# Query and key parts turned by transposing transfers in a two-layer attention and expert kernel

## The chip, the cores and the metric

The kernel runs on one core of a Trainium2 chip. The time is device time from start to end of one execution, in microseconds (us); three executions of the kernel before gave 651.77, 655.46 and 656.43 us, median 655.46 us. The core has TensorE for matrix products (PE in the rows; PEld is its weight load), VectorE (DVE), ScalarE (ACT), GpSimd (POOL) and SyncE (SP, which here only issues transfers). Each runs its own instructions strictly in the order written and waits at semaphores for the others.

## The reference

For 4 sequences of 1024 tokens with 128 features: two attention layers (16 query heads of 8 features on 4 key/value heads; the first causal over all earlier tokens, the second over a window of 32), a layer norm, then one shared and 8 routed experts, of which each token takes 2, and a second layer norm. Cut to what matters here:

```python
x = hidden
x = x + global_latent_attn(rmsnorm(x, norm1_w), ...)   # causal
x = x + local_gqa_attn(rmsnorm(x, norm2_w), ...)       # window of 32
# inside both: q, k = rope(q), rope(k);  q, k = qk_norm(q), qk_norm(k)
#   scores = einsum('bhqd,bhkd->bhqk', q, k) / sqrt(8);  softmax;  einsum with v;  @ wo
x = _layernorm(hidden + x)
x = _layernorm(x + shared_expert(x) + routed_experts(x))
```

## The kernel before

**Tiles and chunks.** The tokens lie in 32 tiles of 128 (8 to a sequence). Queries, keys and values of a layer are prepared in chunks of 4 tiles, named (layer, sequence, first tile); the first four tiles of all are three small chunks of 1, 1 and 2 tiles. There are 18 chunks: 3 small ones, 7 large ones of layer 0 and 8 of layer 1, in the order of `CHUNK_ORDER`.

**Preparing a chunk** is a row of short stages on all engines: squares and their sum, normalise and turn the tokens, project, rotate (`rotate`), square and sum by head, normalise by head, and then the stages that the change touches. `split_heads` (DVE, L1114 and L1116) writes each normalised float32 value as two half-precision parts, the rounded value and the rest, into the buffer `pairs`. `pair_parts` (POOL, L804 and L807) copies the parts a second time, the two parts of the keys crossed over, so that one half-precision product of 32 rows holds all four part products of a head. `turn_parts` (PE, L1300 for keys, L1305 for queries) turns the pairs by 128x128 transposes into PSUM (4 of keys and 16 of queries for a large chunk, the queries in two halves), and `move_parts` (DVE, L1128 for keys, L1131 for queries) copies them from PSUM to `ks` and `qs` (in layer 1 the keys first to `k_rows`, from where `spread_keys` on POOL, L824, spreads them into the block table `kd`). `send_values` issues 16 small transfers on SP for each chunk of layer 1 (L724).

**Attention.** A slot is 1024 columns of scores: PE makes them (`score`, L1370 for layer 0, L1362 for layer 1), ACT takes the exponential (L989), POOL cuts the diagonal ones (L875) or DVE multiplies by the band (L1175), and PE weighs the values with them (`weigh`, L1420 and L1414). There are 320 slots, 288 of layer 0 and 32 of layer 1. Two slots of scores fit in PSUM, so a score product waits for the exponential of two slots before.

**What sets the order.** Everything in the attention part is placed on whole or fractional steps from -40 to beyond 337: slots by `slot_order`, the stages of a chunk by the tables `PREPARE`, `PREPARE_LOCAL`, `PREPARE_SMALL` and `PREPARE_FIRST` (offset from the chunk's start step, stage). Each engine's stream is the list of its own stages in step order; steps are no times, they only set what stands behind what. At the steps of `CLEAR_ROWS_AT` SP issues eight transfers (L739) that fill the row buffer `x_rows` of the experts in HBM with blank rows, 2112 KB each. `WARM` names places where PE makes products of zeros (L1262) that nobody needs. The first score product of a chunk waits until all its parts are in place. The last chunk, (1,3,4), is prepared while PE, ACT and POOL do part of the shared expert's work (`fill_...` stages); then come its four slots.

**Experts.** After the attention part, from about 492 us, come the routed and the rest of the shared experts; the change touches none of that.

## Time and profile before

| | |
|---|---|
| three executions | 651.77, 655.46, 656.43 us |
| median | 655.46 us |
| profiled execution | span 654.1 us; no other time is listed for it |
| PE, DVE, ACT, POOL busy | 568.0, 472.5, 443.2, 373.8 us |
| PE, DVE, ACT, POOL as shares of the span | 87%, 72%, 68%, 57% |

The span runs from the first to the last instruction of the one profiled execution. It is 1.4 us below the median of the three timed ones and inside their spread of 4.7 us. Busy shares are averages over stages with different limits, so what bounds the work is read further below from the rows of single stretches.

### The profile page before, as it was taken

What the parts mean: (1) busy time and instruction counts of PE and PEld (TensorE: products, weight loads), DVE (VectorE), ACT (ScalarE), POOL (GpSimd) and SP (SyncE); (2) the same over time, 40 slices, a digit from 0 to 9 for tenths busy, and PEclk for the clock granted to TensorE, in tenths of its full rate; (3) what the DMA queues carried; (4) which work ended last, traced back from release to release, by engine and by line L of the source; (5) the groups of instructions that cost most, each with busy time, mean ns of one, the idle gap of its engine ahead of it and who ended that gap; (6) DMA issues with size and microseconds to landing.
All of it is one profiled execution on the core that took longest, in us unless ns stands there. A gap on an engine that the chain in (4) does not pass through costs nothing.

```text
span 654.1 us, 17223 instructions
## 1 busy us (share of the span) xinstructions
PE 568.0 (87%) x6461; PEld 329.7 (50%) x6461; DVE 472.5 (72%) x1271; ACT 443.2 (68%) x630; POOL 373.8 (57%) x428
## 2 busy tenths in 40 slices
PE   2587999999999898888999898799989999999961
PEld 1133233243444234343434343345779999999850
DVE  3647678768997579978669889468936758644984
ACT  3576888878878887668787665673557864366654
POOL 3458554745546444743163477753587765777571
PEclk9999999899999999999999998899999989999985
DMA  8445302990000000000000011110043141246334
GB/s 237 198 133 167 101 1 70 305 294 5 3 6 3 2 18 6 18 5 19 18 2 4 4 34 44 35 39 11 5 118 86 49 116 39 80 128 174 132 100 129
DMA packets 56545, 48.02 MB, mean 73 GB/s; under 512 B 27376, under 2 KB 53648, under 8 KB 55808
## 3 DMA queue, kind: packets, MB, share of 16 engines
q1 hardware_dynamic: 45408, 35.64, 19.3%
q0 software_dynamic: 4320, 8.99, 4.0%
q10 hardware_dynamic: 6736, 2.30, 1.4%
q8 instruction: 52, 0.85, 0.6%
q14 instruction: 29, 0.24, 0.1%
HBM read 35.30 MB, written 28.92 MB: 98 GB/s over the span
## 4 chain that ended last, share of the span: by engine, by line
PE 43%; DVE 26%; issue 10%; ACT 8%; POOL 8%; DMA 3%; SPq 1%; ACTq 0%; DVEq 0%; POOLq 0%
PE ps_v L1420 11%; PE ps_gu L1908 6%; ACT prob L989 6%; PE ps_s L1370 5%; PE ps_y L1939 4%; PE ps_v L1414 3%; PE ps_gu L1911 2%; PE ps_p L1289 2%; DVE marked L188 2%; DVE prob L1175 2%; DVE sums L1137 2%; POOL prob L875 2%; PE ps_p L1262 1%; DVE local_inverse L1159 1%; DMA chosen_y<-y_rows 1%
## 5 line engine op out<-in xcount | busy, mean ns | idle before, releaser
L989 ACT ACTIVATE prob<-ps_s 128x1024 f32<-128x1024 f32 x320 | 308.4, 1024 | 87.8 <-PE ps_s L1370 63.3
L1420 PE MATMUL ps_v<-prob,va 128*32 128x512 f32 x1152 | 154.6, 616 | 5.7 <-POOL prob L875 5.7
L1370 PE MATMUL ps_s<-qs,ks 32*128 32x512 f16 x576 | 99.7, 392 | 24.2 <-ACT prob L989 17.0
L1370 PEld LDWEIGHTS ps_s<-qs,ks 32*128 32x128 f16 x576 | 24.6, 91 | 135.0 <-ACT prob L989 95.2
L1663 POOL DMA_INDIRECT y_rows<-y,to_row x71 | 69.2, 975 | 25.3 <-issue 18.0
L875 POOL TENSOR_SCALAR_AFFINE_SELECT prob<-prob 128x1024 f32<-128x1024 f32 x64 | 68.7, 1093 | 21.0 <-ACT prob L989 20.7
L1908 PE MATMUL ps_gu<-rows_t,expert_weights 128*128 128x128 f32 x568 | 70.8, 279 | 0.3 <-ACT expert_weights L1723 0.3
L1908 PEld LDWEIGHTS ps_gu<-rows_t,expert_weights 128*128 128x128 f32 x568 | 67.7, 196 | 0.5 <-issue 0.5
L1700 ACT ACTIVATE gated<-ps_gu 128x512 f32<-128x512 f32 x46 | 27.3, 596 | 52.7 <-PE ps_gu L1908 34.8
L1939 PE MATMUL ps_y<-weights,hidden_t 128*128 (+1 forms) x364 | 50.6, 284 | 6.6 <-DVE hidden_t L1802 6.5
L1802 DVE TENSOR_TENSOR hidden_t<-ps_gu,gated 128x512 f32<-128x512 f32 x46 | 31.7, 689 | 33.2 <-ACT gated L1700 33.1
L804 POOL COPY pairs<-pairs 128x128 f16<-128x128 f16 (+2 forms) x36 | 10.5, 322 | 74.8 <-DVE pairs L1116 74.7
L1159 DVE RECIPROCAL local_inverse<-ps_v 128x128 f32<-128x128 f32 x30 | 28.6, 954 | 30.4 <-PE ps_v L1414 30.2
L1939 PEld LDWEIGHTS ps_y<-weights,hidden_t 128*128 128x128 f32 x364 | 46.3, 198 | 8.1 <-issue 4.3
L789 POOL TENSOR_TENSOR roped<-roped,tsin 128x640 f32<-128x640 f32 (+2 forms) x18 | 28.2, 1568 | 33.6 <-DVE tsin L1077 33.6
L1420 PEld LDWEIGHTS ps_v<-prob,va 128*32 128x32 f32 x1152 | 25.4, 110 | 39.0 <-issue 29.5
L1723 ACT ACTIVATE expert_weights<-weights 128x512 f32 x72 | 41.4, 628 | 2.1 <-issue 2.0
L910 POOL DMA_INDIRECT x_rows<-marked,index x34 | 35.9, 1057 | 9.3 <-issue 8.5
L1175 DVE TENSOR_TENSOR prob<-prob,band 128x1024 f32<-128x1024 f32 x28 | 36.2, 1294 | 1.4 <-ACT prob L989 1.4
L1137 DVE STREAM_TRANSPOSE sums<-ps_v 128x512 f32<-128x512 f32 x32 | 22.8, 713 | 19.9 <-PE ps_v L1420 19.9
L1262 PE MATMUL ps_p<-ident_half,zeros 128*128 128x512 f16 x132 | 35.0, 400 | 1.9 <-DVE qs L1131 1.6
L781 POOL TENSOR_TENSOR xn<-marked,rstd 128x512 f32<-128x512 f32 (+2 forms) x18 | 18.0, 998 | 32.0 <-DVE rstd L1032 32.0
(236 smaller groups left out, 1031.5 us busy)
## 6 DMA issues: line engine op xcount, KB each, us to landing
x_rows<-in_blank SPq DMA_DIRECT2D x8, 2112.0 KB, 13.2
rows<-x_rows SPq DMA_DIRECT2D x72, 66.0 KB
chosen_y<-y_rows SPq DMA_DIRECT2D x8, 512.0 KB, 5.1
weights<-in_weights SPq DMA_DIRECT2D x1, 3456.0 KB, 13.5
vd<-v_rows SPq DMA_DIRECT2D x128, 4.0 KB
out<-result ACTq DMA_DIRECT2D x8, 256.0 KB, 2.3
marked<-in_hidden SPq DMA_DIRECT2D x3, 512.0 KB, 5.7
r_in<-in_hidden SPq DMA_DIRECT2D x6, 256.0 KB, 2.8
```

Source lines behind the costliest of these rows:

```text
L875: pool.affine_select(out=probs_at(n, 0, SLOT_COLS), in_=probs_at(n, 0, SLOT_COLS), compare_op=ALU.is_ge, fill=0.0, base=0, pattern=[[0, SL ...
L910: pool.indirect_dma_start(st["x_rows"], bass.IndirectOffsetOnAxis(ap=st["index"][:, t, n:n + 1], axis=0), st["marked"][:, t, :], None).the ...
L989: act.activation(probs_at(n, 0, SLOT_COLS), scores_at(n, 0, SLOT_COLS), ACT.Exp, scale=HD ** -0.5 / GAIN ** 2).then_inc(exped, 1)
L1137: dve.transpose(sums[:].rearrange("p r b v -> p (r b v)"), sums_bank(q).rearrange("p r q -> p (r q)")).then_inc(sums_turned, 1)
L1175: dve.tensor_tensor(probs_at(n, 0, SLOT_COLS), probs_at(n, 0, SLOT_COLS), band[:], ALU.mult).then_inc(banded, 1)
L1262: pe.matmul(to, st["zeros"][:], ident_half[:].unsqueeze(1).to_broadcast([P, REP, P]), start=bank is not None, stop=bank is not None)
L1370: last = pe.matmul(scores_at(n, j * BANK, BANK).rearrange("p (r q) -> p r q", r=REP), ks[b % QUERY_BATCHES][rows, kt * P:(kt + 1) * P], qs ...
L1420: last = pe.matmul(bank[g * VW:(g + 1) * VW, :, :], va[b % VALUE_BATCHES][:, kt, g, :], probs_at(n + g // 2, g % 2 * BANK, BANK).rearrange ...
L1663: pool.indirect_dma_start(y_rows, bass.IndirectOffsetOnAxis(ap=to_row[:, m, t:t + 1], axis=0), y[m][:, t, :], None).then_inc(y_sent[sent_o ...
L1723: act.activation(expert_weights[m % 2][:, t, :], weights[:, bass.ds(e, 2 * FF)], ACT.Copy).then_inc(weights_copied, 1)
L1908: last = pe.matmul(to[:, t * P:(t + 1) * P], expert_weights[m % 2][:, t, f * P:(f + 1) * P], rows_t[m % 2][:, t, :], start=True, stop=True)
L1939: last = pe.matmul(y_to[:, t, :], hidden_t[n % 2][:, f, t, :], of, start=f == 0, stop=f == 1)
```

## The change

The turning of the parts moves, for the 15 large chunks, from PE (20 transposes) and DVE (3 copies out of PSUM) to two transposing transfers that SP issues, `land_parts`. For this the buffer `pairs` becomes `key_parts` and `query_parts`, `split_heads` makes four instructions of its two (keys first, then queries), `pair_parts` copies the keys before it waits for the queries' split, and `qs` and `ks` are laid out tile by tile, which is how the transfers write them. `split_heads` waits for the landing of the chunk before, `score` for the landing of its own chunk, `spread_keys` for the landing of the keys. The three small chunks keep PE and DVE, with the queries in one turn. The eight fills of `x_rows` move from the early steps to behind the parts of chunks 4 to 11 in `CHUNK_ORDER` (counted from 0). Two entries of `WARM` that stood before removed turns go (7 and 3 products).

```diff
-PREPARE = [..., (26.75, 'pair_parts'), (30, 'turn_parts', 2), (31, 'move_parts', 2), (32.5, 'turn_parts', 0), (33.5, 'move_parts', 0), (33.5, 'spread_keys'), (35.5, 'turn_parts', 1), (37.5, 'move_parts', 1)]
-PREPARE_LOCAL = [..., (24.0, 'pair_parts'), (28, 'turn_parts', 2), (29, 'move_parts', 2), (30.75, 'turn_parts', 0), (32, 'move_parts', 0), (32.0, 'spread_keys'), (36, 'turn_parts', 1), (37, 'move_parts', 1)]
+PREPARE = [..., (26.75, 'pair_parts'), (26.75, 'land_parts'), (32, 'spread_keys'), (33, 'parts_landed')]
+PREPARE_LOCAL = [..., (24.0, 'pair_parts'), (24.0, 'land_parts'), (30, 'spread_keys'), (31, 'parts_landed')]
...
-PREPARE_FIRST = [..., (16.5, 'pair_parts'), (19, 'turn_parts', 2), (18.5, 'move_parts', 2), (19, 'turn_parts', 0), (19, 'move_parts', 0), (20, 'turn_parts', 1), (20, 'move_parts', 1)]
+PREPARE_FIRST = [..., (16.5, 'pair_parts'), (16.5, 'land_parts'), (20, 'parts_landed')]
...
-CLEAR_ROWS_EVERY = 8
+CLEAR_ROWS_AFTER = range(4, 4 + EXPERTS)
...
-WARM = {('turn_parts', 3, 2): (7, 0), ... ('turn_parts', 17, 2): (3, 0), ...}
+WARM = {...}
...
+            def land_parts(chunk, k):
...
+                sp.wait_ge(paired, PAIRINGS * k + PARTS)
+                if b >= QUERY_BATCHES and not layer:
+                    sp.wait_ge(scored, batch_scored(b - QUERY_BATCHES))
+                if layer:
+                    after(sp, keys_out, GROUPS * local_number[chunk])
+                keys = key_parts[:, 0:n].rearrange("p t g i d -> p (t g i d)")
+                sp.dma_start(k_rows[:] if layer else ks[b % QUERY_BATCHES][:, tiles, :], keys, transpose=True
+                             ).then_inc(keys_landed, 16)
+                sp.wait_ge(paired, PAIRINGS * (k + 1))
+                queries = query_parts[:, 0:n].rearrange("p t r g i d -> p (t r g i d)")
+                sp.dma_start(qs[b % QUERY_BATCHES][:, tiles].rearrange("p t r n -> p (t r) n"), queries, transpose=True
+                             ).then_inc(queries_landed, 16)
+                if k in CLEAR_ROWS_AFTER:
...
             def spread_keys(chunk, k):
...
-                pool.wait_ge(parts_out, turn_value(k, TURNS - 1))
+                pool.wait_ge(keys_landed, landed_of(k))
...
             def split_heads(chunk, k):
...
+                elif k:
+                    dve.wait_ge(keys_landed, landed_of(k - 1))
+                    dve.wait_ge(queries_landed, landed_of(k - 1))
...
+                for parts, of in ((key_parts[:, 0:n], normed[:, :, HEADS:, :]), (query_heads[:, 0:n], normed[:, :, 0:HEADS, :])):
+                    dve.tensor_copy(parts[:, :, :, 0, :], of).then_inc(split, 1)
+                    dve.wait_ge(split, done + 1)
+                    dve.tensor_tensor(parts[:, :, :, 1, :], of, parts[:, :, :, 0, :], ALU.subtract).then_inc(split, 1)
+                    done += PARTS
...
-                    pe.wait_ge(parts_out, turns_before(chunk_number[chunk] + 1))
+                    k = chunk_number[chunk]
+                    if chunk in SMALL:
+                        pe.wait_ge(parts_out, TURNS * (k + 1))
+                    else:
+                        pe.wait_ge(queries_landed, landed_of(k))
+                        pe.wait_ge(keys_landed, landed_of(k))
...
-                qs=[both.enter_context(nc.sbuf_tensor(f"qs{b}", [P, REP, S], F16)) for b in range(QUERY_BATCHES)],
+                qs=[both.enter_context(nc.sbuf_tensor(f"qs{b}", [P, TPB, REP, P], F16)) for b in range(QUERY_BATCHES)],
```

The steps of all slots, weighings and chunk starts stay as they were; only the named stages go or move. Three places show it. First PE at the end of the preparation of chunk (0,0,4), the first large one; before (L1300 and L1305 are the turns, L1370 the scores, the last row the first scores of this chunk, L1420 the weighing, L1262 products of zeros):

```order
L1370 MATMUL ps_s<-qs,ks 128x512 x4
L1420 MATMUL ps_v<-prob,va 32x512 x4
L1262 MATMUL ps_p<-ident_half,zeros 128x512 x7
L1300 MATMUL ps_p<-ident_half,pairs 128x128 x4
L1305 MATMUL ps_p<-ident_half,pairs 128x128 x16
L1420 MATMUL ps_v<-prob,va 32x512 x4
L1370 MATMUL ps_s<-qs,ks 128x512 x2
```

and now (L1391 are the scores, L1441 the weighing, L1449 and L1295 other products):

```order
L1449 MATMUL ps_v<-wo,ot 128x128
L1391 MATMUL ps_s<-qs,ks 128x512 x2
L1441 MATMUL ps_v<-prob,va 32x512 x8
L1391 MATMUL ps_s<-qs,ks 128x512 x4
L1441 MATMUL ps_v<-prob,va 32x512 x8
L1391 MATMUL ps_s<-qs,ks 128x512 x2
L1295 MATMUL ps_p<-ident,xn 128x128 x4
```

The turns and the seven products of zeros are gone; the two weighings stand side by side, and the chunk's first score product comes right behind them.

Second, SP from its first wait in the attention part; before (L739 are the fills of `x_rows`, L724 the values):

```order
L729 DMA r_in<-in_hidden 128x4x128
L739 DMA x_rows<-in_blank 32x2x8448 x3
L724 DMA vd<-v_rows 32x4x8 x16
L739 DMA x_rows<-in_blank 32x2x8448 x5
L724 DMA vd<-v_rows 32x4x8 x32
```

and now (L746 and L750 are the transposing transfers, L754 the fills):

```order
L729 DMA r_in<-in_hidden 128x4x128
L746 DMA_TRANSPOSE ks<-key_parts 128x4x128
L750 DMA_TRANSPOSE qs<-query_parts 128x16x128
L746 DMA_TRANSPOSE ks<-key_parts 128x4x128
L750 DMA_TRANSPOSE qs<-query_parts 128x16x128
L754 DMA x_rows<-in_blank 32x2x8448
L746 DMA_TRANSPOSE ks<-key_parts 128x4x128
L750 DMA_TRANSPOSE qs<-query_parts 128x16x128
L754 DMA x_rows<-in_blank 32x2x8448
L724 DMA vd<-v_rows 32x4x8 x16
```

No fill stands before the first transposes any more; each of the eight stands behind the transposes of one chunk, and a chunk of layer 1 has its 16 value transfers ahead of its transposes.

Third, DVE at the split of chunk (0,0,4); before:

```order
L1105 TENSOR_TENSOR sqh<-roped,hi 128x640
L1114 CAST pairs<-sqh 128x80x8
L1116 TENSOR_TENSOR pairs<-sqh,pairs 128x80x8
L1037 TENSOR_REDUCE mean<-sq 128x4
L1039 TENSOR_SCALAR mean<-mean 128x4
L1168 TENSOR_TENSOR marked<-marked,ps_v 128x128
L1128 COPY ks<-ps_p 128x512
```

and now:

```order
L1122 TENSOR_TENSOR sqh<-roped,hi 128x640
L1138 CAST key_parts<-sqh 128x16x8
L1140 TENSOR_TENSOR key_parts<-sqh,key_parts 128x16x8
L1138 CAST query_parts<-sqh 128x64x8
L1140 TENSOR_TENSOR query_parts<-sqh,query_parts 128x64x8
L1054 TENSOR_REDUCE mean<-sq 128x4
L1056 TENSOR_SCALAR mean<-mean 128x4
L1187 TENSOR_TENSOR marked<-marked,ps_v 128x128
```

Two instructions have become four with the same elements in all, and the copies out of PSUM behind them are gone.

## Rows read from the trace of the kernel before

**Rows 1.** Stretches: length; PE, PEld, DVE, ACT, POOL busy (count); PEclk, DMA share, GB/s.

```profile
0.00:492.00 492.00, 428.64 (x5344) 194.67 (x5344) 365.94 (x934) 347.42 (x432) 268.21 (x322) 0.99 0.22 63
65.00:480.00 415.00, 377.84 (x4745) 169.81 (x4746) 323.62 (x802) 306.90 (x375) 222.24 (x238) 0.98 0.16 44
```

**Rows 2.** The chain's shares by engine; waits: engine, releaser, us, times, longest.

```profile
PE 43%; DVE 26%; issue 10%; ACT 8%; POOL 8%; DMA 3%; SPq 1%; ACTq 0%; DVEq 0%; POOLq 0%
...
ACT prob L989 <- PE ps_s L1370: 63.3, 77, 4.5
```

**Rows 3.** The moved groups: busy, mean ns, idle before and its releaser.

```profile
L1305 PE MATMUL ps_p<-ident_half,pairs 128*128 128x128 f16 x256 | 20.3, 223 | 2.3 <-DVE va L1089 1.3 <-DVE k_rows L1128 0.8 <-DVE ks L1128 0.2
L1300 PE MATMUL ps_p<-ident_half,pairs 128*128 128x128 f16 x64 | 6.8, 224 | 3.6 <-POOL pairs L807 3.6
L1131 DVE COPY qs<-ps_p 128x1024 f16<-128x1024 f16 (+1 forms) x33 | 21.8, 664 | 6.1 <-PE ps_p L1305 6.0
```

**Rows 4.** Chain of waits, 65 to 480 us: start, length, turns and copies.

```profile
92.37 0.55 PE ps_p L1305 x8
...
104.85 0.40 DVE ks L1128
...
383.92 0.60 DVE qs L1131
...
474.89 0.61 PE ps_p L1305 x8
```

**Rows 5.** Chunk (0,0,4) in time: start, length, instruction, idle before it.

```profile
56.83 1.04 POOL L807 COPY pairs<-pairs 128x1024 f16<-128x1024 f16 x1
...
60.71 0.39 PE L1370 MATMUL ps_s<-qs,ks 32*128 32x512 f16 x2 [0.17 <-DVE qs L1131]
```

**Rows 6.** DMA issues: engine, count, KB each, median us from issue to landing.

```profile
x_rows<-in_blank SPq DMA_DIRECT2D x8, 2112.0 KB, 13.2
...
marked<-in_hidden SPq DMA_DIRECT2D x3, 512.0 KB, 5.7
r_in<-in_hidden SPq DMA_DIRECT2D x6, 256.0 KB, 2.8
```

**Rows 7.** Split instructions of DVE by form, 0 to 492 us.

```profile
L1116 DVE TENSOR_TENSOR pairs<-sqh,pairs 128x640 f16<-128x640 f32 x15 | 12.4, 825 | 0.5
...
L1114 DVE CAST pairs<-sqh 128x640 f16<-128x640 f32 x15 | 7.4, 494 | 0.5
...
L1116 DVE TENSOR_TENSOR pairs<-sqh,pairs 128x160 f16<-128x160 f32 x2 | 0.7, 326 | 0.1
...
L1114 DVE CAST pairs<-sqh 128x160 f16<-128x160 f32 x2 | 0.5, 244 | 0.1
```

**Rows 8.** The last chunk, (1,3,4), in time, on SP, POOL and PE.

```profile
461.59 10.48 SPq L724 DMA_DIRECT2D vd<-v_rows  x16
...
470.63 1.03 POOL L807 COPY pairs<-pairs 128x1024 f16<-128x1024 f16 x1
...
474.81 2.60 POOL L824 COPY kd<-k_rows 32x512 f16<-32x512 f16 x4 [0.63 <-DVE k_rows L1128]
...
477.50 0.60 PE L1357 MATMUL ps_s<-folding 128*128 128x128 f16 x4 [0.40 <-issue]
```

**Rows 9.** Two neighbouring chunks in time: end of pairing, next split.

```profile
97.74 1.04 POOL L807 COPY pairs<-pairs 128x1024 f16<-128x1024 f16 x1
...
110.72 0.49 DVE L1114 CAST pairs<-sqh 128x640 f16<-128x640 f32 x1
```

**Rows 10.** Weighing on PE at half and at full clock, in time.

```profile
27.90 1.94 PE L1420 MATMUL ps_v<-prob,va 128*32 128x512 f32 x8 [0.84 <-POOL prob L875]
...
59.47 1.07 PE L1420 MATMUL ps_v<-prob,va 128*32 128x512 f32 x8
```

**Rows 11.** Stretches of 10 us, columns as in rows 1.

```profile
100.00:110.00 10.00, 8.44 (x74) 3.45 (x67) 7.99 (x21) 8.50 (x13) 5.92 (x5) 1.00 0.09 5
...
420.00:430.00 10.00, 9.15 (x131) 3.79 (x135) 2.67 (x4) 4.36 (x5) 7.79 (x8) 0.73 0.13 42
```

More of the change, by code:

```diff
@@ L67 @@
 QUARTERS = PARTS * PARTS
-TURNED = REP + 1
-TURNS = 3
+TURNS = 2
 LOCAL_STEPS = 2
@@ L151 @@
 CONSTANTS = sum(CONSTANT_SIZES)
-CLEAR_ROWS_EVERY = 8
+CLEAR_ROWS_AFTER = range(4, 4 + EXPERTS)
 ROWS_CLEARED = EXPERTS + 1
-CLEAR_ROWS_AT = {CLEAR_ROWS_EVERY * (e + 1) - 1: e for e in range(EXPERTS)}
 BAND_STEPS = 15
@@ L801, in pair_parts @@
                 n = size_of(chunk)
+                pool.wait_ge(split, SPLITS * k + PARTS)
+                keys = key_parts[:, 0:n].rearrange("p t g i d -> p (t g) i d")
+                for i in range(PARTS):
+                    pool.tensor_copy(keys[:, :, PARTS + i, :], keys[:, :, 1 - i, :]).then_inc(paired, 1)
                 pool.wait_ge(split, SPLITS * (k + 1))
-                for i in range(PARTS):
-                    pool.tensor_copy(pairs[:, 0:n, REP, :, PARTS + i, :], pairs[:, 0:n, REP, :, 1 - i, :]
-                                     ).then_inc(paired, 1)
-                to_heads = pairs[:, 0:n, 0:REP].rearrange("p t s g i d -> p t (s g) (i d)")
-                pool.tensor_copy(to_heads[:, :, :, PARTS * HD:], to_heads[:, :, :, 0:PARTS * HD]).then_inc(paired, 1)
+                queries = query_parts[:, 0:n].rearrange("p t r g i d -> p (t r g) (i d)")
+                pool.tensor_copy(queries[:, :, PARTS * HD:], queries[:, :, 0:PARTS * HD]).then_inc(paired, 1)
                 issued(paired, PAIRINGS * (k + 1))
```

95 lines of the change are left out of this document (45 added, 50 removed).

## The prediction

> **What bounds the kernel now.** I read the page first. Its busy shares say that PE is the fullest engine, and the chain of waits runs through PE for 43% and through DVE for 26% [rows 2], so both engines from which the change takes work are on the path. The stretches show where: up to 492 us, in the attention part, PE is busy 428.6 us, and between the first large chunk and the end of the last one, 65 to 480 us, PE is busy 377.8 of 415 us (91%), DVE 324 (78%), ACT 307 (74%), POOL 222 (54%) [rows 1]. The waits agree: ACT stood 63.3 us for score products of PE, 77 times [rows 2]. Behind 492 us nothing changes, so the question is how much earlier or later that point comes. The reader is to see two things: PE is nearly full, and no engine is far behind it.
>
> **What is removed.** The 320 transposes of TensorE took 20.3 us (256 of queries, 79 ns of busy time each) and 6.8 us (64 of keys, 106 ns each) [rows 3]; 20 stay, 300 go: 240 x 0.079 + 60 x 0.106 = 25.4 us. DVE's query copies took 21.8 us in 33 [rows 3]; 30 of them go, about 20 us, and with them 15 key copies. None of this is the gain. The chain of waits is the right view: a shorter program can be shorter by no more than what the removed pieces hold on it. Between 65 and 480 us I count 13 pieces of the turns and 12 of the copies on it, 25 in all, 6.8 and 6.4 us together, 13.2 us; the first is the one at 92.37 us, the last the one at 474.89 us, 0.55 and 0.61 us long, and between them copies such as 0.40 and 0.60 us [rows 4]. So the bounds are 0 and -13.2 us. Where a turn drops out of a full PE, ACT is late next, since it is 74% busy against PE's 91% [rows 1]; I take four fifths, **-10.6 us**, nearer to the upper end for that distance.
>
> **What is added on DVE.** A split of 640 columns takes 494 and 825 ns, one of 160 columns 244 and 326 ns [rows 7]. From the two lengths the fixed part of each instruction is 0.16 us. Two more instructions in each large chunk are 0.32 us, x15 = 4.8 us. By DVE's share of the chain, 26% [rows 2], 1.3 us of it counts: **+1.3 us** (bounds 0 and 4.8). POOL's three copies stay three.
>
> **The landing of the first large chunk.** This is the unknown price: no row of before shows a transposing transfer. Queries of a chunk are 512 KB, keys 128 KB. A plain load of 512 KB takes 5.7 us from issue to landing, one of 256 KB 2.8 us, and the longest in the table, 2112 KB that queue behind each other, 13.2 us [rows 6]. I take 5.7 us, the row of the same size, with 2.8 and 13.2 us as ends. For chunk (0,0,4) the pairing ends at 57.87 us and the first score product starts at 60.71 us [rows 5], so turning cost 2.84 us there. Now it starts at 57.87 + 5.7 = 63.57 us: **+2.9 us** (0 to +10.4). The step tables leave nothing else for PE to do in between: both weighings stand ahead of the wait, so PE stands idle for some 6 us, and the clock, full at that place now, is likely to fall. Eight weighing products took 1.94 us at half clock and 1.07 us at full clock [rows 10]; two such groups run before it is back: **+1.7 us** (0 to 3.5).
>
> The Trainium skill speaks on this price on both sides, and neither figure enters the sum. "VectorE: DVE Perf Modes", section "The three transpose paths", has 1309 ns for one 128x128 transpose by DMA and 390 ns by TensorE; no row here shows the first, and the second stands against 79 ns a piece in a row of eight. With 20 such pieces one behind the other a chunk would take an estimated 26 us, and by that the sum would be well over 40 us on the slow side. "Advanced Engine Details and Errata", section "X-Bar Transpose (TRN2)", says that transposing DMAs are as fast as regular ones; by that the sum stays as I have it.
>
> **The landing of the last chunk.** SP issues its 16 value transfers from 461.59 us for 10.48 us, to 472.07 us; the keys are paired by about 470.7 us (where POOL's query copy starts) [rows 8]. The keys' transpose therefore stands behind the value transfers and starts at 472.07 us. With 2.8 us it lands at 474.9 us, and the spreading, 2.60 us, which started at 474.81 us, is not later than now. The queries' transpose follows 0.6 us later and lands at 472.7 + 5.7 = 478.4 us against scores that start at 477.50 us [rows 8]: **+0.9 us** (0 to +8.4).
>
> **Waits that cost nothing, and their cover.** `split_heads` waits for the landing of the chunk before: the nearest neighbours are 110.72 - 98.78 = 11.9 us apart [rows 9], which covers a landing of 5.7 us, not one of 12 us. Behind that wait the whole of DVE would stand, and PE behind it. `spread_keys` on POOL comes two steps earlier than before; behind it stand the diagonal cuts that PE's weighing waits for, and 2.8 us of landing are covered to within a few tenths. The eight fills move behind transposes on SP's queue: their 13.2 us [rows 6] end about when the next chunk's parts are only being split, 13.0 us behind (97.74 to 110.72) [rows 9]; without this cover the transposes would land late by what is left of a fill. The wait of sequence 3's queries for sequence 0's slots moves from DVE to SP and is long fulfilled by then.
>
> **The clock elsewhere.** Between 65 and 480 us the granted clock averaged 0.98 [rows 1], so some 17 us at half clock (2 x 0.02 x 415); one place is 420 to 430 us, at 0.73 [rows 11]. PE's load falls from 377.8/415 to (377.8 - 23)/405, from 91% to 88%. I add one more short fall, **+1.0 us** (0 to +14, the third rival).
>
> **Sum.** -10.6 + 1.3 + 2.9 + 1.7 + 0.9 + 1.0 = -2.8 us. The profiled execution has only its span, 654.1 us, 1.4 us below the median of 655.46; I set the difference on the median: 655.5 - 2.8 = **652.7 us**.
>
> **The rivals.** What a measurement of this kernel can tell from no change is about 1%, 6.6 us.
>
> *The gain arrives whole* (27%). The landing is near 3 us, both landings hide, the clock holds, and all 13.2 us leave the chain: 655.5 - 13.2 + 1.3 = about 644 us. For it: source and destination are on the core, while the 512 KB row reads HBM. Against it: no engine is far behind PE.
>
> *The landings become the bound, slower* (15%). The tiles of one transfer go one after the other instead of side by side, and the landing reaches the longest row, 13.2 us. First chunk +10.4; last chunk 472.7 + 13.2 = 485.9 against 477.5, +8.4; the close neighbours +1.3; the rest as in the sum: -10.6 + 1.3 + 10.4 + 1.7 + 8.4 + 1.3 + 1.0 = +13.5, 669 us. Each us of landing beyond 5.7 costs two, so the gain is gone at 7.1 us, and from 10.4 us on the kernel is slower by 1%. For it: 20 tiles in each chunk and a queue that serves them in order; against it: no load of 512 KB in the trace is that slow [rows 6]. The 1309 ns of the Trainium skill ("VectorE: DVE Perf Modes", "The three transpose paths") would be this case, further out.
>
> *The clock falls oftener* (12%). The turns also kept PE busy. If the time at half clock trebles, 34 us more, a good two fifths of it are lost, +14 in place of the +1.0: 666 us. For it: falls happen already at a load near 90% [rows 1, 11]. Against it: the load falls by three points only.
>
> *Element by element* (3%). If the transfer did not turn in one pass but moved 2 bytes at a time: the value transfers move 32-byte runs, 5 GB/s and a DMA share of 0.09 for 10 us [rows 11], which is 14.4 engine-us for about 1560 runs, 9 ns each; 262144 elements on 16 engines are then 150 us a chunk, and the kernel would take over 2000 us.
>
> **From cases to numbers.** The forecast has 43%; its own range is 647 to 659 us. Faster by over 1% (below 648.9): 25 of the first rival's 27 and 4 of the forecast's 43, 29%. Slower by over 1% (above 662.1): 15, 10 of 12, 3, and 2 of the forecast, 30%. Within 1%: 41%. The range of 642 to 668 us leaves out half of the landing case, the last one, and edges of the others, just under 20%.
>
> **What the profile of the changed kernel would show.** The landing time of the two transposing transfers in the table of DMA issues decides most: about 5.7 us for queries, under 3 for keys. PE's first score product of chunk (0,0,4) near 63.6 us, with clock below 1.00 in the 5 us after it; POOL's spreading of the last chunk near 475 us; DVE's split never waiting for a landing; PE's busy time down by 25 us and DVE's by 21 (26 removed, 5 added); the expert part as long as before. I am wrong if queries land later than 7 us, if DVE waits at the split, or if ACT's 63.3 us of waiting for scores fall by much more than 10 us.

## The result, and the profile after

The changed kernel takes **675.54 us** (median of 4 runs, 674.23 to 676.75) against 655.94 us for the kernel before beside it: 1.029 times as long, interval 1.0246 to 1.0335, 19.6 us slower. I had forecast 652.7 us, with 642 to 668 as range and 30% for slower. The profiled execution has a span of 672.3 us against 654.1, +18.2. Where the runs of a kernel lie far apart its ratio goes by the faster ones alone; this concerns experiment 5, where it leaves out five of ten.

The page of the changed kernel: busy time; the granted clock in 40 slices; the chain's shares; two of the costliest groups.

```profile
PE 565.8 (84%) x6151; PEld 318.7 (47%) x6151; DVE 459.0 (68%) x1262; ACT 443.4 (66%) x630; POOL 381.3 (57%) x428
...
PEclk9997989799988899999899998899987999999985
...
PE 41%; DVE 25%; issue 10%; ACT 9%; POOL 8%; DMA 4%; SPq 3%; ACTq 0%; DVEq 0%; POOLq 0%
...
L1006 ACT ACTIVATE prob<-ps_s 128x1024 f32<-128x1024 f32 x320 | 308.2, 1024 | 104.1 <-PE ps_s L1391 75.2
L1441 PE MATMUL ps_v<-prob,va 128*32 128x512 f32 x1152 | 162.1, 647 | 14.1 <-POOL prob L892 12.6
```

Its DMA issues, columns as in [rows 6]:

```profile
x_rows<-in_blank SPq DMA_DIRECT2D x8, 2112.0 KB, 9.7
...
qs<-query_parts SPq DMA_TRANSPOSE x15, 4.4
...
k_rows<-key_parts SPq DMA_TRANSPOSE x8, 2.4
ks<-key_parts SPq DMA_TRANSPOSE x7, 2.4
```

300 transposes, 25 us of work, left TensorE, and 10 of its products of zeros, and its busy time fell by 2.2 us only (568.0 before): the products that stayed each take longer. The transfers are not slower than I took them: they land after 4.4 and 2.4 us, and I had 5.7 and 2.8 us. And ScalarE, which was to go faster, waits 75.2 us for score products, not less than the 63.3 of before [rows 2].

The stretch between the first large chunk and the end of the last one, columns as in [rows 1]:

```profile
65.00:480.00 415.00, 364.47 (x4404) 150.26 (x4403) 302.40 (x773) 300.49 (x363) 220.01 (x227) 0.94 0.30 73
```

The clock is 0.94 where it was 0.98 [rows 1]. As time at half clock that is 2 x 0.06 x 415 = 50 us against 17 us. The records of the granted clock in the attention part, 58 to 490 us, show nine falls, of 3 to 7 us each, where there were three before (51 and 14 us in all).

Where the time goes is read from the 320 exponentials of ScalarE, which stand in the same order in both kernels. The start of number n against the same one before, in us. The last three columns are kernels of experiments 4, 13 and 6 below; that of 13 has, beside fillers, the spreading of keys back at its old step and earlier fills. Each column is one execution, and executions of the kernel before alone lie between 651.3 and 660.6 us, so differences of 2 or 3 us in the table can be chance.

| n | time before | changed | changed, fillers (4) | changed, all mended (13) | before, no fillers (6) |
|---|---|---|---|---|---|
| 16 | 51.2 | -0.7 | +0.2 | +0.1 | +2.2 |
| 24 | 64.8 | +2.9 | +1.8 | +1.7 | +2.3 |
| 128 | 190.8 | +2.8 | +0.4 | -1.2 | +1.4 |
| 216 | 306.8 | +5.5 | -1.2 | -0.7 | +3.7 |
| 224 | 317.6 | +11.7 | +2.4 | +0.1 | +3.3 |
| 304 | 429.4 | +12.7 | +2.7 | +0.3 | +7.0 |
| 319 | 484.0 | +15.8 | +4.0 | +2.0 | +8.3 |
| end of span | 654.1 | +18.2 | +7.5 | +6.0 | +5.0 |

The loss comes in steps. In the changed kernel all steps down add up to -12.4 us between n = 16 and 319 and all steps up to +28.9. The largest is at n = 216 to 224. POOL and TensorE there (start, length, instruction, idle before it and its releaser):

```profile
312.22 1.02 POOL L916 TENSOR_TENSOR r_rstd<-r_rstd,half 128x4 f32<-128x4 f32 x1 [3.99 <-DVE r_rstd L186]
313.40 3.49 POOL L841 COPY kd<-k_rows 32x512 f16<-32x512 f16 x4 [0.16 <-POOL r_rstd L916]
316.96 2.14 POOL L892 TENSOR_SCALAR_AFFINE_SELECT prob<-prob 128x1024 f32<-128x1024 f32 x2
...
319.15 1.93 PE L1441 MATMUL ps_v<-prob,va 128*32 128x512 f32 x8 [4.43 <-POOL prob L892]
```

The spreading of keys (L841), two steps earlier than before, stands ahead of the two diagonal cuts for which the weighing waits. PE stands 4.43 us, and the eight products behind it take 1.93 us, not the 1.07 us of [rows 10]: the clock has fallen. The same pair, a bare wait (one in which PE has nothing to do) and a fall at it, stands at the first landing. PE there, and behind it a stretch with the columns of [rows 1], its clock at 0.50:

```profile
61.72 0.44 PE L1391 MATMUL ps_s<-qs,ks 32*128 32x512 f16 x2 [3.10 <-DMA qs<-query_parts]
```

```profile
62.00:65.40 3.40, 3.15 (x14) 1.53 (x13) 1.04 (x2) 2.64 (x3) 1.62 (x2) 0.50 0.00 0
```

And at the last landing, on SP and PE, in time:

```profile
474.32 11.53 SPq L724 DMA_DIRECT2D vd<-v_rows  x16
485.96 1.27 SPq L746 DMA_TRANSPOSE k_rows<-key_parts  x1
487.28 1.82 SPq L750 DMA_TRANSPOSE qs<-query_parts  x1
...
491.64 0.72 PE L1379 MATMUL ps_s<-folding 128*128 128x128 f16 x4 [4.25 <-DMA qs<-query_parts]
```

### The profile page after: what moved, and what is told of

The parts are those of the page before. It is cut to its first block, busy times and chain, and to the rows that moved or that the text cites. A ratio compares the mean times of both kernels' runs of the same rounds, so it can differ in the third digit from the quotient of the medians.

```text
span 672.3 us, 16582 instructions
## 1 busy us (share of the span) xinstructions
PE 565.8 (84%) x6151; PEld 318.7 (47%) x6151; DVE 459.0 (68%) x1262; ACT 443.4 (66%) x630; POOL 381.3 (57%) x428
## 4 chain that ended last, share of the span: by engine, by line
PE 41%; DVE 25%; issue 10%; ACT 9%; POOL 8%; DMA 4%; SPq 3%; ACTq 0%; DVEq 0%; POOLq 0%
PE ps_v L1441 10%; ACT prob L1006 7%; PE ps_gu L1929 6%; PE ps_s L1391 5%; PE ps_y L1960 4%; PE ps_v L1435 3%; PE ps_gu L1932 2%; PE ps_p L1308 2%; DVE prob L1194 2%; DVE local_inverse L1178 2%; DVE marked L186 2%; POOL prob L892 2%; SPq L724 2%; PE ps_s L1383 2%; PE ps_p L1281 1%
## 5 line engine op out<-in xcount | busy, mean ns | idle before, releaser
L1006 ACT ACTIVATE prob<-ps_s 128x1024 f32<-128x1024 f32 x320 | 308.2, 1024 | 104.1 <-PE ps_s L1391 75.2
L1441 PE MATMUL ps_v<-prob,va 128*32 128x512 f32 x1152 | 162.1, 647 | 14.1 <-POOL prob L892 12.6
L1391 PE MATMUL ps_s<-qs,ks 32*128 32x512 f16 x576 | 101.5, 403 | 34.5 <-ACT prob L1006 23.2
L1391 PEld LDWEIGHTS ps_s<-qs,ks 32*128 32x128 f16 x576 | 24.6, 91 | 155.8 <-ACT prob L1006 112.4
L821 POOL COPY key_parts<-key_parts 128x128 f16<-128x128 f16 (+2 forms) x36 | 16.7, 492 | 66.7 <-DVE key_parts L1140 66.6
L1441 PEld LDWEIGHTS ps_v<-prob,va 128*32 128x32 f32 x1152 | 25.8, 113 | 51.6 <-issue 32.0
L805 POOL TENSOR_TENSOR roped<-roped,tsin 128x640 f32<-128x640 f32 (+2 forms) x18 | 26.7, 1486 | 33.2 <-DVE tsin L1094 32.8
L1281 PE MATMUL ps_p<-ident_half,zeros 128*128 128x512 f16 x122 | 32.8, 406 | 1.2 <-DVE va L1106 1.2
## 6 DMA issues: line engine op xcount, KB each, us to landing
weights<-in_weights SPq DMA_DIRECT2D x1, 3456.0 KB, 13.2
```

Of the source, the lines that this page charges most:

```text
L1006: act.activation(probs_at(n, 0, SLOT_COLS), scores_at(n, 0, SLOT_COLS), ACT.Exp, scale=HD ** -0.5 / GAIN ** 2).then_inc(exped, 1)
L1281: pe.matmul(to, st["zeros"][:], ident_half[:].unsqueeze(1).to_broadcast([P, REP, P]), start=bank is not None, stop=bank is not None)
L1391: last = pe.matmul(scores_at(n, j * BANK, BANK).rearrange("p (r q) -> p r q", r=REP), ks[b % QUERY_BATCHES][rows, kt, :], qs[b % QUERY_BAT ...
L1441: last = pe.matmul(bank[g * VW:(g + 1) * VW, :, :], va[b % VALUE_BATCHES][:, kt, g, :], probs_at(n + g // 2, g % 2 * BANK, BANK).rearrange ...
```

## The experiments

**Theories.** *Order* (A): the earlier spreading of keys holds up POOL's cuts. *Clock* (B): the turns had kept TensorE busy; without them its waits are bare, and the clock falls. Fillers below are products of zeros that nobody needs. *First landing*: the wait at 61.7 us and the fall behind it. *Fills*: the moved fills of `x_rows` disturb something. The kernel before ran beside each group, at 655.0 to 655.9 us.

**1. Spreading back at step 32** (in the changed kernel)

```diff
-PREPARE_LOCAL = [..., (30, 'spread_keys'), (31, 'parts_landed')]
+PREPARE_LOCAL = [..., (32.0, 'spread_keys'), (33, 'parts_landed')]
```

> The changed kernel, with one entry of the step table put back: the spreading of keys of a sequence's later chunks (spread_keys) at step 32 again, and its bookkeeping at 33. On POOL the diagonal cuts of the next weighings then stand ahead of the key copies, as before the change. Theory A (order on POOL: the key copies ahead of the cuts hold up PE's weighings at 312 and 425 us of the changed kernel, and the clock falls behind each such stop): about 6 us come back, all of it at one or two places, so 669.5 us, and half-clock time in the records falls from 87 us by at least 15. Theory B (the missing turns and copies leave PE with short waits all over the attention part, and the clock falls at many of them whatever POOL does): 0 to 2 us, 674 to 676 us. Theory C (landings are late): no effect or slower.

Measured 676.47 us, ratio 1.0293 [1.0223, 1.0363]: no gain. The wait at that place is mended for the larger part, 1.66 us instead of 4.43, cuts first and then the keys:

```profile
319.88 1.94 PE L1441 MATMUL ps_v<-prob,va 128*32 128x512 f32 x8 [1.66 <-POOL prob L892]
```

but the clock falls there all the same, and falls in the next places too; between 65 and 480 us it is 0.93. The step at n = 216 to 224 only shrinks from +6.2 to +3.6 us, and half-clock time grows. Theory A alone is not the cause.

**2. The same step alone, in the kernel before**

```diff
-PREPARE_LOCAL = [..., (32.0, 'spread_keys'), (36, 'turn_parts', 1), (37, 'move_parts', 1)]
+PREPARE_LOCAL = [..., (30.0, 'spread_keys'), (36, 'turn_parts', 1), (37, 'move_parts', 1)]
```

> The kernel before, with one number of the change alone: the spreading of keys of a sequence's later chunks at step 30 instead of 32; all chunks are still turned by TensorE. Theory A (the order on POOL, key copies ahead of the diagonal cuts, costs by itself): slower than before by 4 to 8 us, 660 to 664 us, with PE waiting for a diagonal cut near 312 and 425 us. Theory B: 655 to 658 us, since the turns keep PE busy behind the wait. Here the key copies also wait for the turn's copies, which stand at step 29, so a gain is not expected by either.

Measured 659.90 us, 1.0065 [1.0036, 1.0095]: 4.0 us slower, and its trace has the stop at one place, worth 5.6 us between n = 216 and 224:

```profile
312.83 1.94 PE L1420 MATMUL ps_v<-prob,va 128*32 128x512 f32 x8 [4.13 <-POOL prob L875]
```

The eight products take 1.94 us: the clock falls here too. So the order has a price of its own, 4 us with the fall at the wait; I had priced it at tenths.

**3. Filler at the old steps of the turns**

```diff
+PREPARE: (30, 'keep_full', 1), (32.5, 'keep_full', 2), (35.5, 'keep_full', 2); PREPARE_LOCAL: at 28, 30.75, 36
+            def keep_full(chunk, k, products):
+                for _ in range(products if open_tiles else 0):
+                    pe.matmul(sums_bank(open_tiles[-1]), st["zeros"][:], ...)
```

> The changed kernel, with filler work for TensorE at the steps where the turns of a chunk used to stand: in each large chunk 1, 2 and 2 products of zeros, 512 columns each, into an accumulation that is open anyway (they add zero). That is 75 products, at full clock about 0.22 us each, 16 us more work on PE, where 25 us of turns were taken away; nothing else is changed. Theory B (the clock falls because PE is less full): half-clock time in the attention part falls from about 55 us to below 30, and the kernel is faster in spite of the added work, 664 to 670 us. Theory A (POOL's order): the added work costs part of its 16 us on a full PE, 678 to 685 us, and the clock at 318 us of the changed kernel still falls. No effect within 3 us would say that the filler pays only for itself.

Measured 682.26 us, 1.0386 [1.0330, 1.0442]: 6.7 us slower than the changed kernel. The clock stays at 0.94. This is the number that the order theory had expected, and the clock theory missed. But only 37 of the 75 products were made, as the edit leaves them out wherever no accumulation is open, and none of them stood at a wait (the last figure is PE's idle time before them):

```profile
L1314 PE MATMUL ps_v<-ident_half,zeros 128*128 128x512 f16 x37 | 12.2, 397 | 0.0
```

Nor is the added work shown to be what costs the 6.7 us: this trace has two stops without a releaser, 1.72 and 2.50 us at 179 and 199 us, and its part behind number 319 takes 179.6 us against 172.5. So the run says only that filler at these steps does not hold the clock. The next run puts it at the waits.

**4. Filler at the waits**

```diff
+FILLER = {('score', 20): 13, ('score', 46): 3, ('score', 57): 3, ('score', 76): 4, ('score', 88): 4, ('score', 97): 2,
+  ('wo', 22): 3, ('score', 156): 3, ('score', 177): 6, ('score', 188): 3, ('score', 192): 9, ('project', 14, 1): 6,
+  ('weigh', 114): 18, ('weigh', 149): 8, ('weigh', 158): 22, ('score', 258): 3, ('score', 265): 20, ('score', 316): 18}
```

> The changed kernel, with filler products of zeros for TensorE not at the old steps of the turns but at the 18 places where its trace now shows PE waiting 0.5 us or more: 3 for a wait of 0.85 us, 13 for the first landing of 3.1 us, 18 and 22 ahead of the two weighings that wait 4.43 and 5.36 us for a diagonal cut, 18 ahead of the first score of the last chunk, 4.25 us. All of them run while PE would stand, so no work is taken out and no wait is made shorter. Clock theory (the clock falls because PE's waits are bare, and each fall costs 1.7 to 3.4 us): half-clock time in the attention part falls from 51 us to under 20 and the time to about 660 us (655 to 665). Rival (the waits are the loss, the clock only follows): the time stays within 3 us of 675.5, since each wait is as long as before.

Measured 665.45 us, 1.0175 [1.0102, 1.0248]: **10.1 us come back by work that nobody needs**. The four runs lie between 663.3 and 671.3 us, those of the changed kernel between 674.2 and 676.8. The fillers stand in the waits and do not shorten them much; at the diagonal cut of 319.15 us above, 4.43 us bare and then products at half clock have become 4.5 us with fillers and products at full clock:

```profile
307.93 4.06 PE L1286 MATMUL ps_p<-ident_half,zeros 128*128 128x512 f16 x18
312.43 1.06 PE L1447 MATMUL ps_v<-prob,va 128*32 128x512 f32 x8 [0.43 <-POOL prob L893]
```

Between 65 and 480 us, columns as in [rows 1]:

```profile
65.00:480.00 415.00, 383.48 (x4553) 162.02 (x4554) 309.05 (x790) 306.77 (x374) 227.69 (x236) 0.99 0.31 75
```

The clock is 0.99, at half clock the records have 10 us in the attention part (51 without the fillers). The clock theory holds, and its rival (the clock only follows) falls; 665.45 us is at the upper end of the 655 to 665 us expected. Of the step at 216 to 224, +6.2 us in the changed kernel, 3.6 are left: the price of the order with the clock held.

**5. The fillers, and spreading back at step 32**

> The same fillers (7, 8 and 14 in front of the three weighings that wait for a diagonal cut) together with the spreading of keys back at step 32. Clock theory: with the clock held, the 3 to 5 us of PE's shorter stops show now, so 3 to 5 us faster than the fillers alone, about 656 us. Rival: as spreading alone did, nothing.

The fillers ahead of the three weighings are 6, 8 and 14 here. Measured 664.93 us over ten runs that lie between 654.2 and 670.9, 1.0041 [0.9995, 1.0088]: the median is that of experiment 4, a miss, and the 656 us expected are reached by the shortest runs only. The profiled execution is one of the longer ones, 669.39 us. The step at 216 to 224 is down to +0.8, as expected of the order, but two new stops stand at 172 and 195 us, where PE waits for nothing that the trace shows:

```profile
162.53 0.95 SPq L755 DMA_DIRECT2D x_rows<-in_blank  x1
...
168.41 1.05 PE L1447 MATMUL ps_v<-prob,va 128*32 128x512 f32 x5
172.26 1.05 PE L1447 MATMUL ps_v<-prob,va 128*32 128x512 f32 x3 [2.80 <-issue]
```

The DMA queues of the same run between 168 and 173 us (packets, MB, share of 16 engines):

```profile
q8 instruction: 1, 0.02, 1.4%
```

The stop cuts one group of eight products in two. One packet of an instruction queue is served around it, while a fill of 2112 KB, issued at 162.53 us, is under way. That alone proves little: this queue has 49 packets in the whole changed kernel, which has no such stop.

**6. The kernel before without its fillers**

```diff
-WARM = {('weigh', 37): (6, 1), ('score', 138): (2, 0), ...}
+WARM = {}
```

> The kernel before with its table of filler products emptied: 122 products of zeros, 35 us of PE's busy time, are gone, everything else stands. Clock theory: bare waits bring the falls into the kernel before as well, slower by 8 to 20 us (664 to 676 us) with less work, half-clock time in the attention part from 14 to 40 us or more. Rival (the fillers only fill time): within 3 us of 656, or faster.

Measured 666.24 us, 1.0165 [1.0107, 1.0223]: 11.2 us slower without the 132 products, on which PE had been busy for 35 us (the 122 of the expectation are those of the changed kernel).

```profile
65.00:480.00 415.00, 361.87 (x4589) 161.83 (x4588) 318.45 (x797) 305.12 (x372) 216.38 (x233) 0.95 0.15 43
```

The clock drops to 0.95, nearly as in the changed kernel, and the records have 44 us at half clock, 14 with the fillers. It is the same mechanism without any transposing transfer in it. The profiled execution is the shortest of the four, 660.78 us, so the table above shows less than the median does.

**7. The fills at their old steps**

```diff
-CLEAR_ROWS_AFTER = range(4, 4 + EXPERTS)
+CLEAR_ROWS_AT = {8 * (e + 1) - 1: e for e in range(EXPERTS)}
```

> The changed kernel, with the eight fills of x_rows (2112 KB each) issued at their old times, one after every eighth score, instead of behind the transposes of eight chunks. Theory (moved fills take no part in the loss): within 2 us of 675.5, with stalls at 319 and 434 us as before. Rival (fills run beside the instruction fetches of PE and beside the value transfers in the middle of the kernel, and hold them up): 3 to 8 us faster, since the fills then lie ahead of 85 us. In two of the runs with fillers or a turned first chunk, PE stood 1.7 to 4.5 us with nothing to wait for in the trace while a fill was under way and a packet of the instruction queue landed at the end; if that is what a fill does, such stops are gone here.

Measured 681.13 us, 1.0399 [1.0335, 1.0463]: 5.6 us slower. SP now has transposes ahead of the fills too, so that these go out from 59.6 to 145.4 us, where the kernel before had them from 40.1 to 113.3. And transposes stand behind a fill:

```profile
117.57 0.61 SPq L758 DMA_DIRECT2D x_rows<-in_blank  x1
118.23 1.26 SPq L747 DMA_TRANSPOSE k_rows<-key_parts  x1
119.54 7.17 SPq L751 DMA_TRANSPOSE qs<-query_parts  x1
...
126.96 2.60 POOL L845 COPY kd<-k_rows 32x512 f16<-32x512 f16 x4 [6.30 <-DMA k_rows<-key_parts]
...
133.56 0.60 PE L1395 MATMUL ps_s<-qs,ks 32*128 32x512 f16 x2 [7.21 <-ACT prob L1010]
```

The keys land 8.7 us after their issue instead of 2.4, POOL stands 6.30 us before its spreading, DVE's head sums wait for a square of POOL behind that, ScalarE for these sums, and PE for ScalarE, 7.21 us. The fills had to be moved once the parts travel by DMA.

**8. The fills at later steps, in the kernel before**

```diff
-CLEAR_ROWS_AT = {CLEAR_ROWS_EVERY * (e + 1) - 1: e for e in range(EXPERTS)}
+CLEAR_ROWS_AT = {s: e for e, s in enumerate((43, 58, 67, 82, 106, 125, 142, 155))}
```

> The kernel before, with one part of the change done alone: the eight fills of x_rows issued where the changed kernel has them (about 86, 104, 118, 134, 163, 187, 211 and 229 us) instead of one after every eighth score. Theory F (a fill beside the local blocks' many short products can hold up an instruction fetch of PE): some executions are 3 to 10 us slower, 655 to 665 us, and scattered, with stops of PE of over 1 us and no releaser between 160 and 240 us. Rival: within 2 us of 655.5, as my prediction priced it.

Measured 657.13 us, 1.0008 [0.9977, 1.0040]: the rival, no difference. The fills did not go out quite where the change has them (from 88 to 226 us), since they stood behind value transfers on SP's queue:

```profile
112.61 4.45 SPq L739 DMA_DIRECT2D x_rows<-in_blank  x3
...
159.21 0.60 SPq L739 DMA_DIRECT2D x_rows<-in_blank  x1
...
198.40 11.75 SPq L739 DMA_DIRECT2D x_rows<-in_blank  x3
...
256.42 1.61 SPq L739 DMA_DIRECT2D x_rows<-in_blank  x1
```

Fills moved this far cost the kernel before nothing, those between 159 and 210 us included.

**9. Fillers in the kernel before**

> The kernel before, with fillers at its own 11 bare waits (2 to 14 products). Clock theory: its half-clock time in the attention part, 13.7 us, falls below 7 us and the kernel gains 2 to 5 us, 651 to 654 us. Rival: no difference (its time is not set by the clock any more). If it gains as much as the changed kernel does, fillers are worth the same in both; the clock theory says much less here.

Measured 657.71 us, 1.0020 [0.9994, 1.0046]: no difference, although its trace has no half-clock time left between 58 and 490 us. The 2 to 5 us that the clock theory expected are missed. Fillers give the changed kernel 10 us and this one nothing, so they do not speed up every kernel, and time at half clock is not worth the same everywhere: at the 0.25 us for each us of experiment 4, the 14 us gone here should have given 3.4.

**10. The first large chunk on TensorE again**

```diff
-PREPARE_FIRST = [..., (16.5, 'land_parts'), (20, 'parts_landed')]
+PREPARE_FIRST = [..., (19, 'turn_parts', 1), (18.5, 'move_parts', 1), (19, 'turn_parts', 0), ...]
-WARM = {('weigh', 37): (6, 1), ...
+WARM = {('turn_parts', 3, 1): (7, 0), ('weigh', 37): (6, 1), ...
```

> The changed kernel, with the first large chunk (0,0,4) turned by TensorE and VectorE as before the change, and the seven warming products ahead of that turn back; the other 15 large chunks stay with transposing transfers. Theory (the first landing stands bare, and the clock falls behind it): the first score product of that chunk starts 1 us earlier and the scores behind it run at full clock, so score number 24 stands 2.5 to 3.5 us earlier and the whole kernel about 3 us, 672.5 us. Rival (later waits swallow it, because POOL or ACT sets the pace further on): the lead is gone by 130 us and the kernel stays within 1 us of 675.5.

The other large chunks are 14, not 15. Measured 676.84 us, 1.0307 [1.0247, 1.0367]. Number 24 stands at -0.0, so 2.9 us are won there as forecast, and number 128 at +12.0: two stops like those of experiment 5 (4.03 us at 175 and 4.51 us at 199 us, no releaser) and falls of the clock take it away. The median is neither the 672.5 us of the theory nor within the rival's 1 us of 675.5.

**11. All together, with early fills**

```diff
-CLEAR_ROWS_AFTER = range(4, 4 + EXPERTS)
+CLEAR_ROWS_AFTER = (3, 3, 4, 5, 6, 7, 7)
+FILLER |= {('turn_tokens', 7): 2, ('score', 236): 3, ('score', 282): 2, ('score', 138): 2}
```

The kernel is that of experiment 5 with these two edits; the eighth fill is issued at the eighth score's step. In the trace the first three fills go out from 60.3 us on, right behind the transposes of chunk (0,0,4), and the last at 139.2 us.

> The fillers together with spreading at step 32, and the eight fills of x_rows moved: one at the eighth score, two behind the transposes of chunk (0,0,4), one or two behind those of the next four large chunks, so that the last is issued near 135 us, before the local blocks of the second layer begin; four more small fillers (2 or 3 products) stand where the clock still fell. In the run with fillers and spreading, PE stood 2.80 and 4.34 us at 172 and 195 us behind the local blocks' many short products, with nothing to wait for in the trace, while a fill was under way and a packet of the instruction queue was served, and its ten times lay between 654 and 671 us. Theory F (the fills hold up PE's instruction fetches there): these stops are gone, the times lie close together, 653 to 659 us. Rival (the stops have another cause, or the fills now hold up the transposes of the first chunks): as scattered as before, median 660 us or more.

Measured 660.48 us over twelve runs, 655.8 to 663.4, 1.0054 [1.0028, 1.0080]. The scatter is halved and the stops without releaser between 160 and 240 us are gone, as Theory F said; the median misses its 653 to 659. That the fills brought the stops is not shown: four fillers were added as well, three of the six kernels with transfers and with fills between 160 and 240 us have no such stop (the changed one, experiments 1 and 4), and experiment 8 has none with fills there. What the stops are stays open.

**12. The same, with the first large chunk on TensorE**

> The last kernel with all fillers, the spreading at step 32 and early fills, and in addition the first large chunk turned by TensorE and VectorE again with its seven warming products; three of the eight fills now run from the eighth score on, as in the kernel before. Theory (the bare first landing is what is left of the loss: score number 24 stood 4.4 us and score 48 stood 6.1 us later than before): both leads shrink to 1 us or less, the kernel comes to 655 to 657 us, level with the kernel before, and the 280 turns that are still gone gain at most 1 to 2 us, since with TensorE's turns gone it is ScalarE that sets the pace. If the removed turns were worth the 10.6 us that I forecast, it would have to stand below 650 us. Rival (another stop takes the place of the first landing): it stays at 660 us.

Three of the eight fills go out at 39.7 to 41.0 us here. Measured 668.57 us, 1.0195 [1.0136, 1.0255]: worse, a miss. Up to number 128 it leads the kernel before by 3.6 us, the most of any kernel here; then fillers wait for a bank that is named in the table and now holds something else. The longest:

```profile
361.21 0.39 PE L1299 MATMUL ps_p<-ident_half,zeros 128*128 128x512 f16 x1 [2.26 <-DVE route_slot L188]
```

**13, 14. The filler chooses its bank**

```diff
-                    products = FILLER[place]
+                products = FILLER.get(place, products)
+                if products and place[0] not in ('turn_parts', 'fill_gate') and place != ('score', 4):
                     bank = None if open_tiles else min(range(SIDES), key=lambda side: taken[side])
```

> The kernel with fillers, spreading at step 32 and early fills, but every filler now goes into the open accumulation, or, where none is open, into the side bank that was taken longest ago, instead of a bank named in the table. Theory A (fillers waiting for a bank that the missing turns have shifted eat part of the gain): the waits of 1.6 us for v_rows and 1.1 to 1.9 us for marked ahead of or behind a filler go, and the kernel is 2 to 4 us faster than the 660.5 us of its twin, 656 to 658 us. Rival B (ScalarE sets the pace): within 1.5 us of 660.5.

> The same choice of banks in the kernel that also turns its first large chunk on TensorE. In its twin four fillers waited 1.52, 1.64, 2.26 and 1.6 us for VectorE at 235, 344, 361 and 283 us, and score number 264 stood 3.8 us later than before while number 190 had stood 1.5 to 3.6 us earlier. Theory A: these 5 to 7 us come back, 661 to 663 us against 668.6, with score 312 at or ahead of its old time. Rival B: 666 us or more, and the loss lies in the part behind 490 us, where PE stood 4.6 us with nothing to wait for (0.7 us before).

Measured 660.21 us, 1.0061 [1.0031, 1.0092], and 660.28 us, 1.0086 [1.0054, 1.0117]. With the first chunk on TensorE the median is 8.3 us lower, and three of the four filler waits are gone, 5.4 us of them. But the named banks are not shown to be all of it: the two profiled executions differ by 4.3 us, of which 3.6 lie behind number 319, and number 312 stands at +2.0, not at or ahead of its old time as Theory A said. Without the first chunk on TensorE nothing moves, the number of Rival B (of the waits named there, the 1.6 us for v_rows and the 1.9 us for marked are still in its trace). Rival B's reason is not shown either: ScalarE still waits 51.2 us for the score products of layer 0 between 65 and 480 us, 53.7 before. In the end it makes no difference by which way the first chunk is turned. No kernel with the transfers beats the kernel before: the best are 15 us ahead of the changed kernel and still 0.5 to 0.6% behind.

The first of the two, 65 to 480 us, and its longest stop behind 490 us, beside the one stop of this kind of the kernel before:

```profile
65.00:480.00 415.00, 380.82 (x4549) 161.13 (x4547) 311.65 (x790) 306.77 (x374) 229.52 (x238) 0.99 0.31 73
...
495.20 0.33 PE L1450 MATMUL ps_p<-prob,group_ones 128*32 128x32 f32 x14 [2.67 <-issue]
```

```profile
488.57 0.43 PE L1414 MATMUL ps_p<-prob,group_ones 128*32 128x64 f32 x21 [0.67 <-issue]
```

With its fillers PE is as busy as before (380.8 against 377.8 us), the clock is better, 12 us of DVE's work are gone, and ScalarE's exponentials and token work still take 306.8 us, as before. The program is not faster.

## Why the prediction was wrong

**The clock elsewhere: +1.0 us on record, the main miss.** I saw that falls happen at a load near 90%, and reasoned from the average load, 91 to 88%. The falls came at waits in which PE had nothing to do, and no average shows these. Half-clock time went from 17 to 50 us by the mean clock, 33 us more (37 by the records): the third rival, which said 34 us more, +14 us and 666 us, and to which I gave 12%. The fillers give 10.1 us back for 41 us less at half clock, where the sum had charged 1.0. Three of the nine falls stand at waits of over 3 us that the change made or lengthened: the landing (3.10 us) and two diagonal cuts (4.43 and 5.36 us; the second was 3.41 before). The other six stand beside waits of 0.5 to 2 us. Whether these six come from the missing turns, as the clock theory has it, no run shows by itself; experiment 3 put filler at their steps, half of what was meant, and the clock did not rise.

**The removed work: -10.6 us, mis-sized.** The pieces on the chain give a bound, not a gain. With the clock held, the largest lead over the kernel before anywhere is 3.6 us (experiment 12, n = 128), and 2 us with all chunks on transfers (n = 160 to 192 of experiment 13), about a quarter and less of the 13.2 us of pieces. Only eight of the 25 pieces, 3.9 us, lie ahead of n = 128, so up to there the lead is near what they held; behind it no lead grows, and at n = 319 experiments 12 to 14 stand at +2 to +4 us. What takes the rest is not shown; single executions differ by as much.

**`spread_keys` two steps earlier: "covered to within a few tenths", wrong.** The landing was covered; its place in POOL's order was not. It costs 4.0 us alone (experiment 2, the fall at it included); in the changed kernel the step there is 6.2 us with the fall and 3.6 us with the clock held (experiment 4).

**The first landing: +2.9 and +1.7 us, right in mechanism, too high.** Queries land in 4.4 us, and the score product starts at 61.72 us, not 63.57; the pairing also ended 0.9 us earlier, at 56.96. The clock falls as said; the exponential number 24 stands 3.6 us later relative to number 16, against 4.6 forecast. The term seems to weigh less in the end, as experiments 13 and 14, with and without it, take the same time.

**The last landing: +0.9 us on record, +3.1 measured** between n = 312 and 319. That the transposes stand behind the 16 value transfers was right; they took 11.53 us instead of 10.48. By its lag of 12.7 us at n = 312 PE would have started the last scores at 490.2 us; it started at 491.64, so the landing itself is 1.4 us. PE's wait of 4.25 us was bare, and the clock fell behind it, at 492.0 us.

**The split: +0.3 us a chunk on DVE, right** (rows of the changed kernel, answering to [rows 7]; 226 + 293 + 420 + 693 ns against 494 + 825):

```profile
L1138 DVE CAST key_parts<-sqh x18: 181/226/227, 14.4 to 481.5; 128x128 f16<-128x128 f32 x15, 128x32 f16<-128x32 f32 x2, 128x64 f16<-128x64 f32 x1
L1138 DVE CAST query_parts<-sqh x18: 218/420/472, 14.7 to 481.9; 128x512 f16<-128x512 f32 x15, 128x128 f16<-128x128 f32 x2, 128x256 f16<-128x256 f32 x1
...
L1140 DVE TENSOR_TENSOR key_parts<-sqh,key_parts x18: 192/293/294, 14.6 to 481.7; 128x128 f16<-128x128 f32 x15, 128x32 f16<-128x32 f32 x2, 128x64 f16<-128x64 f32 x1
L1140 DVE TENSOR_TENSOR query_parts<-sqh,query_parts x18: 293/693/693, 15.0 to 482.4; 128x512 f16<-128x512 f32 x15, 128x128 f16<-128x128 f32 x2, 128x256 f16<-128x256 f32 x1
```

DVE never waits for a landing there. PE's busy time was to fall by 25 us and fell by 2.2, since its products ran longer at half clock: the whole run has 87 us of it against 40 before, and half of the 47 us more, 24 us, is an estimate of the stretching. DVE's was to fall by 21 and fell by 13.5. By groups the copies are 26.5 us less, as counted, and the split 5.8 us more; the rest are small instructions that take longer now and then (`spare`, L1049, `route_slot`, L186), for which I have no cause.

**The expert part: "as long as before", wrong by 2.4 us.** From number 319 to the end it takes 172.5 us, 170.1 before. PE's stops without a releaser there add up to 2.5 us against 0.7, and to 4.8 us in experiment 13. They do not settle it: experiments 7 and 9 have 2.6 and 2.7 us of such stops, and this part takes 170.1 and 170.0 us there. The cause stays open.

None of the three signs of being wrong that I had named came: queries landed in 4.4 us, DVE never waited at the split, and ScalarE's waits for scores did not fall. All three watched the landings and the gain; none watched the clock or POOL's order.

The two pages I had weighed: the Trainium skill, "VectorE: DVE Perf Modes", section "The three transpose paths", gives 1309 ns for a 128x128 transpose by DMA; here 16 of them in one transfer landed in 4.4 us, 0.28 us each, issue included. The Trainium skill, "Advanced Engine Details and Errata", section "X-Bar Transpose (TRN2)", says that they are as fast as regular transfers; the trace agrees, 4.4 us for 512 KB within the core against 5.7 us for the plain load of that size from HBM [rows 6].

## What to carry to other kernels

Before work is taken from TensorE, look for the bare waits that the change leaves or makes, the long ones first and not these alone, rather than at the average load; then fill those waits, and expect the list of fillers, the banks named in it included, to be out of date with every change of the stream. A step that is moved on a queue is priced by what now stands behind it, even when what it waits for is long there. And the pieces of removed work on the chain bound the gain; here a quarter of them was the most that any execution showed as a lead.

## What the runs showed of the hardware

- A transposing transfer within SBUF: 2.4 us from issue to landing for 128 KB, 4.4 us for 512 KB (medians of the changed kernel), issued in 1.2 to 1.3 us and mostly about 2 us. Behind a fill of 2112 KB the issue alone took 7.17 us.
- TensorE's clock had only its two levels, 1.2 and 2.4 GHz; in the changed kernel, busy 88% of the time between 65 and 480 us, it fell at single waits of 3.10, 4.25, 4.43 and 5.36 us, and also beside waits of 0.5 to 2 us; the falls here lasted 3 to 10 us. An us less at half clock was worth 0.25 us of the changed kernel (10.1 of 41); in the kernel before 31 us more cost 11.2 (experiment 6), and 14 us less gave nothing (experiment 9).
- PE stopped 1.7 to 4.5 us, with nothing to wait for in the trace, twice each between 170 and 200 us in the kernels of experiments 3, 5 and 10, which have more products in PE's stream than the changed kernel. Experiment 4 has still more of them and fills at nearly the same times, and no such stop; the cause is open.
